# First layer of blocks 2 and 3 as Strassen products on quadrants, with sums of its weights made in block 1

**Profiler page.** One profiled execution on the slowest core, in us unless ns is written; L12 is line 12 of the kernel. 1 busy time (PEld: TensorE's weight loads), 2 busy tenths in 40 slices (PEclk: granted clock), 3 DMA queues, 4 the chain that ended last, 5 costly groups with the idle time before them and its releaser, 6 DMA issues.

```text
span 1515.4 us, 25981 instructions; the slowest of 8 cores (1508.8 to 1515.4 us)
## 1 busy us (share of the span) xinstructions
PE 1482.6 (98%) x8432; PEld 753.3 (50%) x8432; DVE 831.4 (55%) x1926; ACT 539.8 (36%) x1005; POOL 88.8 (6%) x164
## 2 busy tenths in 40 slices
PE   6998999999999999999999999999999999999998
PEld 2446888884444444444444444444444444444443
DVE  4888676765375555444346645544444654445324
ACT  4545656534352343331122333332112233333111
POOL 2111000022110000000100000000010000000000
PEclk9999999999999999999999999999999999999999
DMA  9986888798883889878563388887765248798752
GB/s 303 315 290 164 217 188 209 214 218 262 239 296 98 216 199 225 215 196 215 154 221 98 106 202 203 214 215 200 205 197 156 98 138 193 195 198 195 210 152 83
DMA packets 234978, 299.74 MB, mean 198 GB/s; under 512 B 173536, under 2 KB 173664, under 8 KB 232288
## 3 DMA queue, kind: packets, MB, share of 16 engines
q1 hardware_dynamic: 215936, 220.47, 56.0%
q0 software_dynamic: 18912, 77.61, 16.1%
HBM read 217.29 MB, written 41.94 MB: 171 GB/s over the span
## 4 chain that ended last, share of the span: by engine, by line
PE 94%; DMA 3%; DVE 1%; issue 1%; ACT 1%; SPq 0%; DVEq 0%; ACTq 0%
PE ps L915 38%; PE ps L803 14%; PE ps L1015 12%; PE ps L956 12%; PE ps L825 7%; PE ps L1036 4%; PE ps L838 4%; PE ps L854 2%; PE ps L875 2%; DMA ringA<-k 1%; DMA PT<-P 1%; DMA xb<-x 0%; DMA ringP<-wps 0%; ACT ringP L1100 0%; ACT g L1192 0%
## 5 line engine op out<-in xcount | busy, mean ns | idle before, releaser
L915 PE MATMUL ps<-ringA,h 128*128 128x512 fp8e4 x2688 | 591.1, 380 | 0.4
L915 PEld LDWEIGHTS ps<-ringA,h 128*128 128x128 f16 x2688 | 258.9, 98 | 318.1 <-issue 13.2
L803 PE MATMUL ps<-xn,ringA 128*128 128x512 f16 x1024 | 236.8, 382 | 1.4 <-ACT xn L1085 1.4
L1121 ACT ACTIVATE P<-T,mng 128x384 f16<-128x384 f32 (+2 forms) x256 | 149.3, 584 | 140.2 <-DVE mng L1507 139.6
L1015 PE MATMUL ps<-ringA,h 128*128 128x512 fp8e4 x768 | 171.0, 379 | 0.0
L1107 ACT ACTIVATE h<-ps,small 128x512 f16<-128x512 f32 x128 | 87.8, 688 | 213.9 <-PE ps L803 213.9
L803 PEld LDWEIGHTS ps<-xn,ringA 128*128 128x128 fp8e4 x1024 | 100.8, 98 | 124.3 <-issue 5.2
L1507 DVE CUSTOM_DVE_ANT_0 T<-ps,mask 128x384 f32<-128x384 f32 (+2 forms) x256 | 125.1, 528 | 52.7 <-PE ps L854 52.5
L825 PE MATMUL ps<-xn,ringP 128*128 128x512 f16 x512 | 120.9, 379 | 0.0
L1015 PEld LDWEIGHTS ps<-ringA,h 128*128 128x128 f16 x768 | 75.1, 98 | 90.7
L956 PE MATMUL ps<-h,ringA 128*128 128x256 f16 x992 | 110.7, 273 | 0.0
(11 more groups left out here) (119 smaller groups left out, 1210.8 us busy)
## 6 DMA issues: line engine op xcount, KB each, us to landing
ringA<-k SPq DMA_DIRECT2D x130, 512.0 KB, 5.0
ringA<-w1s SPq DMA_DIRECT2D x96, 512.0 KB, 4.8
stage<-wp POOLq DMA_DIRECT2D x20, 1024.0 KB, 16.2
ringP<-wps SPq DMA_DIRECT2D x40, 512.0 KB, 4.8
ringA<-w0s SPq DMA_DIRECT2D x24, 512.0 KB, 6.6
ringA<-w2s SPq DMA_DIRECT2D x24, 512.0 KB, 4.2
wps<-ringP POOLq DMA_DIRECT2D x16, 512.0 KB, 8.3
w1s<-ringA POOLq DMA_DIRECT2D x16, 512.0 KB, 4.8
```

The costliest lines, as they stand in the source:

```text
L803: ins = e.matmul(ps[bk][:], w[:, col:col + 128], xn[:, kc * 512:kc * 512 + 512], start=kc == 0, stop=kc == 7)
L915: ins = e.matmul(ps[bk][:], a[:, kc * 256 + c * 128:kc * 256 + c * 128 + 128], w[:, :, kc, :], start=fresh and kc == 0, stop=kc == 15, ski ...
L1121: e.activation(dst, src, AF.Exp, bias=mng[:, col:col + 1], scale=-1.0, accum_out=sums[:, col:col + 1]).then_inc(a_exp, 1)
```

**Starting point.**

| what | value |
|---|---|
| time, median of 3 runs | 1520.95 us (1514.55, 1520.95, 1614.82) |
| the profiled execution's own time | 1516.94 us |
| its span, slowest core | 1515.4 us |
| spans of the cores | 1508.8 to 1515.4 us |
| PE (TensorE matmul) busy | 1482.6 us, 98% of the span |
| DVE (VectorE) busy | 831.4 us, 55% |
| ACT (ScalarE) busy | 539.8 us, 36% |
| chain of waits | PE 94%, DMA 3%, DVE 1%, issue 1%, ACT 1% |
| mean granted TensorE clock by core | 0.997 to 1.000 |

**Reference program.**

```python
xn = layernorm(x)                                   # x: [8, 2048, 1024]
# s: attention of 16 heads with rope and a causal window of 250, then an output projection
h = s0 * (concat([xn, -xn]) @ sign(k0))             # [.., 4096]: the same as xn @ D, D = sign(k0[:1024]) - sign(k0[1024:])
h = relu(h) * 2
h = relu(s1 * (h @ sign(k1))) * 2                   # 4096 x 4096
g = silu(s2 * (h @ sign(k2)))                       # 4096 x 1024
out = x + s * g
```

**Patch.** Phase A of blocks 2 and 3 makes the first layer as seven products on quadrants in each of eight rounds: a product is 8 matmuls of 256 tokens, from raw D or from one of four sums of D (tile t), and from xn or one of four sums of xn (`token_sums`). The products are combined in `f0m_combine` on VectorE and written to h1 by `f0m_evict` on ScalarE. The sums of D are made in block 1's second layer (`d_sums` on VectorE, casts on ScalarE) and stored to memory; the output projection's weights of block 1 are loaded at t = 46. The sums of h1 are made over 2048 columns at a time (`h1_bulk`, after round 5 and at t = 1) and 4096 (`h1_s4`, at t = 6) instead of 512. Blocks 0 and 1 keep their first layer.

```diff
+F0_FROM = 2
+F0_ROUNDS = ["q k 1 6 7 2 5 v 4 3".split()] + ["1 6 q 7 2 k 5 4 v 3".split()] * 6 + ["q k 1 6 7 2 5 v 4 3".split()]
...
+F0_BANK = {1: 0, 2: 0, 6: 1, 5: 2, 3: 2, 7: 5, 4: 6}
+F0_RAW = {1: (0, 0), 2: (0, 1), 3: (1, 1)}
+F0_T = {5: 0, 7: 1, 6: 2, 4: 3}
...
+            def load_d(g):
+                if g < 2:
+                    e.wait_ge(p_qk, 32)
+                    e.wait_ge(p_v, 16)
+                    if g == 0:
+                        for i in range(4):
+                            e.wait_ge(s_dst[i], 16 * 2)
+                else:
+                    e.wait_ge(v_dx, 2 * (g - 1))
...
+                e.dma_start(d_tiles(g)[0][:], dw0.ap()[g]).then_inc(s_dl[g % 2], 16)
...
+                        if b == 1 and t % 5 == 2 and 12 <= t < 42:
+                            load_d((t - 2) // 5)
+                        if b == 1 and t == 46:
+                            for j in range(4):
+                                load_q(b, "wo", j)
...
+                        if b == 1:
+                            for g in (2 * j, 2 * j + 1):
+                                e.wait_ge(a_t0, 3 * g + 3)
+                                e.dma_start(dw0t.ap()[g], d_tiles(g)[1][:]).then_inc(s_t0[g % 2], 16)
...
+            def f0_product(b, g, m):
+                n = m0_no(b, g)
+                bk = F0_BANK[m]
+                fresh = m not in (2, 3)
+                if fresh:
+                    wait_bank(bk)
+                ring_wait(e, ("d", b, g))
+                ring_wait(e, ("t", b, g))
+                if g == 0 and m == 6:
+                    e.wait_ge(v_xs, 4 * (b - F0_FROM) + 4)
+                if m == 2:
+                    e.wait_ge(a_s10, n + 1)
+                elif m == 3:
+                    e.wait_ge(d_c220, n + 1)
+                dt, tt = [ring_tile((k, b, g))[:].bitcast(F8) for k in "dt"]
+                for fc in range(2):
+                    for kc in range(4):
+                        if m in F0_RAW:
+                            kh, k2 = F0_RAW[m]
+                            col = ((kh * 2 + fc) * 8 + k2 * 4 + kc) * 128
+                            w = dt[:, col:col + 128]
+                        else:
+                            col = F0_T[m] * 1024 + (fc * 4 + kc) * 128
+                            w = tt[:, col:col + 128]
+                        if m in (1, 2, 4):
+                            th, k2 = {1: (0, 0), 2: (0, 1), 4: (1, 1)}[m]
+                            o = (k2 * 4 + kc) * 512 + th * 256
+                            a = xn[:, o:o + 256]
+                        else:
+                            a = xs[m][:, kc * 256:kc * 256 + 256]
+                        ins = e.matmul(ps[bk][:, fc * 256:fc * 256 + 256], w, a,
+                                       start=fresh and fc == 0 and kc == 0, stop=fc == 1 and kc == 3,
+                                       skip_group_check=True)
+                ins.then_inc(p_m0, 1)
+                bank_free[bk] = {1: (a_s10, n + 1), 2: (a_f0, 32 * b + 4 * g + 1), 6: (d_s20, n + 1), 7: (d_s30, n + 1),
+                                 5: (d_c220, n + 1), 4: (d_c210, n + 1), 3: (d_c120, n + 1)}[m]
...
-                for kind, _r, j in phase_a(b):
-                    if kind == "f":
-                        f0_unit(b, j // 4, j % 4)
-                    elif kind == "v":
-                        v_unit(b, j)
-                    else:
-                        qk_unit(b, j, int(kind == "k"))
+                if b < F0_FROM:
+                    for kind, _r, j in phase_a(b):
+                        if kind == "f":
+                            f0_unit(b, j // 4, j % 4)
+                        elif kind == "v":
+                            v_unit(b, j)
+                        else:
+                            qk_unit(b, j, int(kind == "k"))
+                else:
+                    for r in range(8):
+                        for kind in F0_ROUNDS[r]:
+                            if kind == "v":
+                                v_unit(b, r)
+                            elif kind in "qk":
+                                qk_unit(b, r, int(kind == "k"))
+                            else:
+                                f0_product(b, r, int(kind))
...
+            def f0m_evict(b, g, m):
+                n = m0_no(b, g)
+                par = g % 2
+                if m == 1:
+                    e.wait_ge(p_m0, m0_done(b, g, 1))
+                    e.copy(s1[par][:], ps[0][:]).then_inc(a_s10, 1)
+                    return
+                if m == 2:
+                    e.wait_ge(p_m0, m0_done(b, g, 2))
+                    name, part = "a11", ps[0]
+                elif m == 5:
+                    e.wait_ge(d_c220, n + 1)
+                    name, part = "a22", s1[par]
+                elif m == 4:
+                    e.wait_ge(d_c210, n + 1)
+                    name, part = "a21", s3[par]
+                elif m == 3:
+                    e.wait_ge(d_c120, n + 1)
+                    name, part = "a12", s2[par]
+                else:
+                    return
+                e.activation(quad(h1, name)[:, g * 512:(g + 1) * 512], part[:], AF.Relu,
+                             scale=sg[:, 0:1]).then_inc(a_f0, 1)
...
+                    if b == 1 and 7 <= t < 47:
+                        dg, part = divmod(t - 7, 5)
+                        if part < 3:
+                            d_cast(dg, part)
...
+            def h1_bulk(b, first, last):
+                cols = slice(first * 512, last * 512 + 512)
+                a11, a21, a22, t2, t3 = [quad(h1, n)[:, cols] for n in ("a11", "a21", "a22", "s2", "s3")]
+                e.wait_ge(a_f0, 32 * b + 4 * last + 4)
+                mark(e.tensor_sub(t3, a11, a21))
+                settle()
+                mark(e.tensor_add(a21, a21, a22))
+                settle()
+                e.tensor_sub(t2, a21, a11).then_inc(v_h1, last - first + 1)
+            def h1_s4(b):
+                e.wait_ge(v_h1, 8 * b + 8)
+                e.tensor_sub(quad(h1, "s4"), quad(h1, "s2"), quad(h1, "a12")).then_inc(v_s4, 1)
+            def token_sums(b):
+                x = xn[:].rearrange("p (z k t n) -> p z k t n", z=2, k=4, t=2)
+                x11, x12, x21, x22 = x[:, 0, :, 0], x[:, 1, :, 0], x[:, 0, :, 1], x[:, 1, :, 1]
+                t1, t2, t3, t4 = [xs[m][:].rearrange("p (k n) -> p k n", k=4) for m in (5, 6, 7, 3)]
+                n = 4 * (b - F0_FROM)
+                e.wait_ge(s_xT, 16 * 4 * b)
+                e.wait_ge(p_w, 70 * b)
+                e.tensor_add(t1, x21, x22).then_inc(v_xs, 1)
+                e.tensor_sub(t3, x11, x21).then_inc(v_xs, 1)
+                e.wait_ge(v_xs, n + 1)
+                e.tensor_sub(t2, t1, x11).then_inc(v_xs, 1)
+                e.wait_ge(v_xs, n + 3)
+                e.tensor_sub(t4, t2, x12).then_inc(v_xs, 1)
+            def f0m_combine(b, g, m):
+                n = m0_no(b, g)
+                par = g % 2
+                bank = ps[F0_BANK[m]]
+                e.wait_ge(p_m0, m0_done(b, g, m))
+                if m == 6:
+                    e.wait_ge(a_s10, n + 1)
+                    if g >= 2:
+                        e.wait_ge(a_f0, 32 * b + 4 * (g - 1))
+                    else:
+                        e.wait_ge(a_r12, wg2(b - 1, par) + 1)
+                        e.wait_ge(a_r22, wg2(b - 1, par) + 1)
+                    e.tensor_add(s2[par][:], s1[par][:], bank[:]).then_inc(d_s20, 1)
+                elif m == 7:
+                    e.wait_ge(d_s20, n + 1)
+                    e.tensor_add(s3[par][:], s2[par][:], bank[:]).then_inc(d_s30, 1)
+                elif m == 5:
+                    e.wait_ge(d_s30, n + 1)
+                    e.tensor_sub(s1[par][:], s3[par][:], bank[:]).then_inc(d_c220, 1)
+                elif m == 4:
+                    e.wait_ge(d_c220, n + 1)
+                    e.tensor_add(s3[par][:], s3[par][:], bank[:]).then_inc(d_c210, 1)
+                elif m == 3:
+                    e.tensor_sub(s2[par][:], s2[par][:], bank[:]).then_inc(d_c120, 1)
+            def d_sums(g, part):
+                dt, tt = d_tiles(g)
+                y = dt[:].bitcast(U16).rearrange("p (c f z n) -> p c f z n", c=2, f=2, z=2)
+                y11, y12, y21, y22 = y[:, 0, :, 0], y[:, 1, :, 0], y[:, 0, :, 1], y[:, 1, :, 1]
+                x1, x3, x2, x4 = [tt[:, i * 1024:(i + 1) * 1024].bitcast(U16).rearrange("p (f n) -> p f n", f=2)
+                                  for i in range(4)]
+                if part == 0:
+                    e.wait_ge(s_dl[g % 2], 16 * (g // 2 + 1))
+                    e.tensor_scalar(dt[:].bitcast(U32), dt[:].bitcast(U32), 6, 0x03030303,
+                                    op0=ALU.logical_shift_right, op1=ALU.bitwise_and).then_inc(v_dy, 1)
+                    e.wait_ge(v_dy, 2 * g + 1)
+                    e.tensor_scalar(y12, y12, 0x0808, None, op0=ALU.bitwise_or).then_inc(v_dy, 1)
+                elif part == 1:
+                    e.wait_ge(v_dy, 2 * g + 2)
```

(145 more changed lines are left out.)

1 line of the change is left out of this document (added).

**Estimate beforehand.** The prediction took TensorE to bound the kernel where the change acts. It summed -13.7 us for fewer matmuls, +14 for VectorE's ordered work and +2 for block 1 to about +2 us: 1518 us, range 1507 to 1532.

**Outcome.** The kernel now needs 0.71% more time.

| | before | after |
|---|---|---|
| median time | 1516.72 us (20 runs) | 1533.76 us (20 runs) |
| ratio to before | | 1.0071, 95% interval 1.0056 to 1.0086 |
| span of the profiled execution, slowest core | 1515.4 us | 1531.4 us |
| median span of the eight cores | 1510.8 us | 1517.5 us |

So the kernel is slower by 0.7%, beyond the measurement's noise, where almost no change was forecast.

The account below looks back on a forecast made before the run.

Parts of the forecast that it names:

- Fewer matmuls save 6.8 us a block: Phase A, blocks 2 and 3: 448 matmuls of 256 columns replace 256 of 512, 54.6 us become 47.8; 13.7 us saved in all.
- The ordered work of VectorE gives back some 7 us a block: Phase A, blocks 2 and 3: TensorE waits for C22, 2048-column sums, token sums and conversions; 14 us lost for both blocks.
- In block 1 the sums add work in a stage with room and may delay single combines, 2 us: Block 1: D sums add about 24 us to VectorE and 30 us to ScalarE; delayed single combines cost 2 us.
- The sum: Whole kernel: -13.7 + 14 + 2, about +2 us, no measurable change.

**Why the prediction was wrong.**

It forecast 1518 us with no measurable change, a range of 1507 to 1532 us; the median was 1533.76 us, and the kernel is slower by 0.71% (0.56% to 0.86%), some 10.8 us where 2 us were forecast. The main cause is double, and each half was measured alone. The sums of D (the first layer's weights) made in block 1's second layer cost 0.32%: with their stores the small transposes of the attention's probabilities land late, and the output projection's weights, now loaded late, go ahead of the last of these transposes. The products in blocks 2 and 3 cost 0.39%: TensorE's waits for VectorE, and the lower clock behind one of them, take more than the fewer matmuls give.

- *Fewer matmuls save 6.8 us a block.* Nearly. A matmul of 256 columns is followed by the next after 109.1 ns, one of 512 after 215.9 ns, so 256 wide ones took 55.3 us and 448 narrow ones take 48.9: 6.4 us a block. The forecast's 213 ns came from 94 or 95 matmuls counted in a window of 20 us, which include those cut by its edges. The Trainium skill (TensorE: Matmul & The Clock Gate, Back-to-back issue gap) gives for single matmuls at full clock a gap of N / 2.4 GHz plus about 2.5 ns, a fixed part that halving the width pays twice; the trace agrees, with 109.1 and 215.9 ns.
- *The ordered work of VectorE gives back some 7 us a block.* Right in sum and in places. In phase A (the first layer and the projections q, k and v) the stage went from 98.3 to 99.2 us where 6.4 us were saved, so the waits give back 7.3 us. The profile shows them as idle time of TensorE: 1.7 us until the four sums of tokens are made, 1.2 us for the first quadrant that the last product of a round needs, 0.17 us for it in each of five rounds, 1.3 us for it behind the sums of 2048 columns, and 1.8 us for the converted weight tiles of the second layer's first unit, 6.9 us in all. Each delays the next matmul by up to 0.17 us more than its idle time, as matmuls overlap; before had one such wait, of 0.6 us. Not in the forecast: up to 1.8 us on some cores for a tile of the projections' weights, before 0.7 us at most.
- *What was left out of that step: the clock.* Behind the 1.8 us wait for the converted tiles the granted clock fell to the 1.2 GHz level for 3.4 us in 6 cases of 16 (two blocks on eight cores), 1.7 us each (a second layer of 209.7 us in place of 208.0). With the conversions moved ahead of the last combines, the wait and the lower clock were gone on all cores and phase A took 97.6 us in block 2; the ratio was 1.0041 (1.0015 to 1.0068) in place of 1.0071, a gain not clear of noise.
- *In block 1 the sums add work in a stage with room and may delay single combines, 2 us.* This step failed, and its mechanism more than its size. VectorE and ScalarE had room, as said: VectorE got 18.2 us more (24 in the forecast) and was busy for 126 of 216 us, TensorE waited for it once, 0.4 us on one core, and the probabilities that it waited for in the middle of the stage were ready within half a microsecond of the time before. The step did not look at DMA, 87% busy there before and 99% after. The stage went from 208.0 to 212.3 us (210.3 to 215.9), with every wait over half a microsecond one for transposed probabilities, and on four of eight cores 3.4 us at half the clock with one of them. With the sums made and not stored, the waits in the middle of the stage were gone on all cores and the longest transpose took 9.6 us instead of 14.1. Whether the stores do it by their bytes alone or also by holding up the loads of x behind them in GpSimd's queue stays open. With D's loads on GpSimd's queue instead of SyncE's the stage grew to 218.6 us, and the transposes, still on SyncE's, took up to 18.9 us. The Trainium skill says (DMA: Bandwidth & Descriptors, Issuing engines are not separate DMA queues) that DMAs started by any engine run on the same 16 DMA engines and interleave; this run agrees, as taking the loads out of the transposes' queue did not make the transposes land sooner.
- *The move of the output projection's weights was not counted at all.* Their 2 MB stood in SyncE's queue ahead of the last transpose and cost 1.3 to 2.4 us on each core. Issued two units later, that wait was gone on all cores and the stage took 208.4 us, with the DMA engines as full as in the change; a part of that low figure is luck, as fewer of the other waits came in that one execution.
- *The sum.* The forecast adds up what a typical core loses: 2 us. In the profiled runs the median core lost 6.7 us, with 4.3 us from block 1's second layer and 2.0 us from the two phases A. The metric takes the slowest of eight. In 19 executions of before the slowest core lay 2.3 to 6.4 us above the median of the eight, in 12 of after 2.9 to 15.2 us, three times 14 or more. The new waits, of 0.3 to 3.9 us and with or without a stretch of the lower clock, fall differently on each core and run. In the profiled run of after the slowest core also waited 8.2 us in block 0's second layer, where nothing was changed, and had 10.2 us at half the clock there. Single cores of three other changed kernels had such a stage of 218.1 to 219.6 us against a median of 211, the one profile of before had none over 214.1. Whether the change has a part in this stays open, and how much of the 10.8 us it makes was not measured.

**What to carry to other kernels.**

Where TensorE has no idle time, count what a change adds to every queue that it waits for, DMA above all: VectorE and ScalarE had room here, and a small transpose with a deadline still came late. The mean busy share of the DMA engines does not decide it: with the weights issued two units later they were 100% busy, and five of eight cores lost under half a microsecond. What is in flight, and what stands ahead in the queue, when the small transfer is issued decides. Place large loads with slack behind small transfers without it, in the queue's own order. A stall of some two microseconds can cost nearly twice its length by the clock, and where the slowest of eight cores counts, random waits count by the worst core.

**What the runs showed of the hardware.**

- Idle times of TensorE of 1.8 to 4.7 us often, not always, had 3.4 us at half the granted clock with or right behind them: 6 times in 16 behind 1.78 us in the change; a wait of 3.9 us had it too, one of 2.5 us in the same stage had not. One such stretch lengthened a stage from 208.0 to 209.7 us.
- The issue of two tiles on SyncE took 3.05 us behind 2 MB of loads in the same queue, and 0.82 us ahead of them, with the DMA engines 99 to 100% busy over the stage in both kernels.
- A transpose of one tile of probabilities landed 6.5 us after its issue in the median and 10.1 us at most with the DMA engines 84 to 88% busy; with them 98% busy and more 7.6 us and 14.1 us.
- All eight cores kept the full granted clock over nearly the whole span (means of 0.992 to 0.998 in the change), with TensorE 96% busy on the slowest.
- Making each sum on VectorE over 1024 fp16 columns took 0.68 us, over 2048 1.22 us, and over 512 before the change 0.43 us: four small ones cost 1.7 where one large one costs 1.2, but the large ones block what stands behind them.
